# A limit on the bytes outstanding in the load queue, and eleven chunks in the last group

## The diff under test

The last group's 64 tiles come in 11 chunks instead of 8, and the first of them has 12 tiles instead of 20. Ahead of every load SyncE waits for an earlier load to have landed, so that with the new one no more than 52 tiles of 64 KB (3.4 MB) are outstanding, 24 tiles (1.5 MB) in the last group. The order of the loads and the wait for the ring stay. A part of x and u counts as 8 tiles.

```diff
@@ -31,7 +31,7 @@
 PART_TILES = TILES // PARTS
 
 
-GROUPS = [(4, [4] * 16), (3, [6] * 10 + [4]), (1, [20, 15, 10, 7, 5, 3, 3, 1])]
+GROUPS = [(4, [4] * 16), (3, [6] * 10 + [4]), (1, [12, 8, 8, 7, 7, 6, 5, 4, 3, 3, 1])]
 LAST = len(GROUPS) - 1
 
 DIRECT_CHUNKS = 2
@@ -44,6 +44,10 @@
 
 RING_FIRST = [0, 0, GROUPS[0][0] * P * TILES]
 RING = RING_FIRST[LAST] + GROUPS[LAST][0] * P * TILES
+
+
+
+OUTSTANDING = [52, 52, 24]
 
 
 def chunks_of(group):
@@ -57,6 +61,29 @@
 def first_group_chunks_under(columns):
 
     return sum(at < columns for _, _, at, _ in chunks_of(0))
+
+
+def in_order_of_issue():
+
+    loads = []
+    for g, (blocks, counts) in enumerate(GROUPS):
+        for i, (before, count, _, _) in enumerate(chunks_of(g)):
+            if g == 0 and before % PART_TILES == 0:
+                loads.append(("xu", 0, before // PART_TILES, PART_TILES))
+            loads.append(("adj", g, i, count * blocks))
+    return loads
+
+
+def landed_first(n):
+
+
+    loads = in_order_of_issue()
+    left = OUTSTANDING[loads[n][1]] - loads[n][3]
+    for m in range(n - 1, -1, -1):
+        left -= loads[m][3]
+        if left < 0:
+            return loads[m]
+    return None
 
 
 def build(nc, xu, adj, out):
@@ -126,18 +153,22 @@
             return slice(FIRST_BLOCK[g] * D, (FIRST_BLOCK[g] + GROUPS[g][0]) * D)
 
         def sync_program(sp):
-            for g, (blocks, _) in enumerate(GROUPS):
-                for i, (before, count, at, first) in enumerate(chunks_of(g)):
-                    if g == 0 and before % PART_TILES == 0:
-                        part = before // PART_TILES
-                        cols = slice(part * 2 * PART_TILES * D, (part + 1) * 2 * PART_TILES * D)
-                        sp.dma_start(x_and_u[:, cols], xu[part]).then_inc(xu_loaded[part], 16)
-                    width = count * blocks * P
-                    if g == 1:
-
-                        sp.wait_ge(adj_used, first_group_chunks_under(at + width))
-                    block = adj[first:first + width * P].rearrange("(p c) -> p c", p=P)
-                    sp.dma_start(adj_ring[:, at:at + width], block).then_inc(adj_loaded[g][i], 16)
+            for n, (kind, g, i, _) in enumerate(in_order_of_issue()):
+
+                pace = landed_first(n)
+                if pace is not None:
+                    sp.wait_ge(xu_loaded[pace[2]] if pace[0] == "xu" else adj_loaded[pace[1]][pace[2]], 16)
+                if kind == "xu":
+                    cols = slice(i * 2 * PART_TILES * D, (i + 1) * 2 * PART_TILES * D)
+                    sp.dma_start(x_and_u[:, cols], xu[i]).then_inc(xu_loaded[i], 16)
+                    continue
+                _, count, at, first = chunks_of(g)[i]
+                width = count * GROUPS[g][0] * P
+                if g == 1:
+
+                    sp.wait_ge(adj_used, first_group_chunks_under(at + width))
+                block = adj[first:first + width * P].rearrange("(p c) -> p c", p=P)
+                sp.dma_start(adj_ring[:, at:at + width], block).then_inc(adj_loaded[g][i], 16)
 
             sp.wait_ge(normed_ready, LAST + 1)
             sp.dma_start(out[:, group_cols(LAST)], normed[:, group_cols(LAST)]).then_inc(out_stored, 16)
```

## The program it belongs to

```python
# x, u: 8192 x 64 float32; adj: 8192 x 8192 float32
keep = (u >= 0.1).astype(x.dtype)
x_drop = x * keep / (1.0 - 0.1)
y = x + jnp.matmul(adj, x_drop)
out = (y - mean(y, -1)) / sqrt(var(y, -1) + 1e-5)
```

## Where the time went without the edit

| | |
|---|---|
| time, median of 3 runs | 125.99 us (125.33 to 126.14) |
| span of the profiled execution (core 7, the slowest) | 124.1 us |
| spans of all cores in it | 122.0 to 124.1 us |
| TensorE busy | 77.3 us (62%) |
| DMA, mean of the span | 307 GB/s |
| chain that ended last | DMA 53%, SyncE's queue 32%, PE 11% |

### Its profile

One profiled execution on the slowest core, in us unless ns is written; L12 is line 12 of the kernel. 1 busy time (PEld: TensorE's weight loads), 2 busy tenths in 40 slices (PEclk: granted clock), 3 DMA queues, 4 the chain that ended last, 5 costly groups with the idle time before them and its releaser, 6 DMA issues.

```text
span 124.1 us, 938 instructions; the slowest of 8 cores (122.0 to 124.1 us)
## 1 busy us (share of the span) xinstructions
PE 77.3 (62%) x402; PEld 29.6 (24%) x402; DVE 16.1 (13%) x48; ACT 2.2 (2%) x4; POOL 1.1 (1%) x8
## 2 busy tenths in 40 slices
PE   0009935479443676965709887556398674749990
PEld 0002211021110111211101143222042222149990
DVE  0300110302103011030030104300000000100602
ACT  0000000000000000000000003100000000000000
POOL 3000000000000000000000000000000000000000
PEclk9999999958999855599996799999959999986999
DMA  3999999999998999999999999999999999999710
GB/s 70 244 296 283 356 341 300 358 326 371 338 323 316 327 388 322 323 345 356 327 341 327 339 348 345 315 334 348 302 315 345 323 336 349 330 353 306 251 43 11
DMA packets 6627, 38.06 MB, mean 307 GB/s; under 512 B 864, under 2 KB 1504, under 8 KB 3168
## 3 DMA queue, kind: packets, MB, share of 16 engines
q1 hardware_dynamic: 6336, 37.78, 92.2%
q10 hardware_dynamic: 288, 0.23, 0.5%
HBM read 37.75 MB, written 0.26 MB: 306 GB/s over the span
## 4 chain that ended last, share of the span: by engine, by line
DMA 53%; SPq 32%; PE 11%; issue 1%; DVE 1%; ACT 0%
DMA adj_ring<-adj_chunks 53%; SPq L140 24%; PE acc L173 9%; SPq L134 8%; PE back L201 1%; PE back L180 1%; DVE normed L258 0%; ACT std L162 0%; DVE stats L244 0%; PE back L211 0%; DVE mean_var L249 0%; DVE rstd L253 0%
## 5 line engine op out<-in xcount | busy, mean ns | idle before, releaser
L173 PE MATMUL acc<-adj_ring,x_and_u 128*64 128x512 f32 (+2 forms) x376 | 74.0, 541 | 43.9 <-DMA adj_ring<-adj_chunks 43.7
L173 PEld LDWEIGHTS acc<-adj_ring,x_and_u 128*64 128x64 f32 x376 | 26.4, 157 | 90.5 <-DMA adj_ring<-adj_chunks 59.8
L221 DVE SCALAR_TENSOR_TENSOR x_and_u<-x_and_u 128x512 f32<-128x512 f32 x8 | 5.5, 693 | 53.9 <-DMA x_and_u<-xu 53.9
L232 DVE COPY acc_sb<-acc 128x512 f32<-128x512 f32 (+2 forms) x3 | 1.5, 514 | 38.6 <-PE acc L173 38.6
L226 DVE TENSOR_SCALAR x_and_u<-x_and_u 128x512 f32<-128x512 f32 x8 | 3.4, 426 | 0.3
L162 ACT ACT_TABLE_LOAD x1 | 1.3, 1283 | 76.5 <-DVE mean_var L249 76.5
L180 PE MATMUL back<-twofold,acc_sb 128*128 128x64 f32 x16 | 2.4, 281 | 0.0
L180 PEld LDWEIGHTS back<-twofold,acc_sb 128*128 128x128 f32 x16 | 2.0, 191 | 0.8 <-issue 0.8
L237 DVE TENSOR_TENSOR summed<-back,x_and_u 128x256 f32<-128x256 f32 (+1 forms) x2 | 0.8, 392 | 10.0 <-PE back L180 10.0
L258 DVE TENSOR_SCALAR normed<-summed,mean_var,rstd 128x64 f32<-128x64 f32 x7 | 1.7, 311 | 0.1
L162 ACT ACTIVATE std<-mean_var,eps 128x4 f32<-128x4 f32 (+2 forms) x3 | 0.9, 296 | 43.3 <-DVE mean_var L249 43.3
(11 more groups left out here) (6 smaller groups left out, 0.7 us busy)
## 6 DMA issues: line engine op xcount, KB each, us to landing
adj_ring<-adj_chunks SPq DMA_DIRECT2D x16, 1024.0 KB, 28.4
adj_ring<-adj_chunks SPq DMA_DIRECT2D x10, 1152.0 KB, 34.8
x_and_u<-xu SPq DMA_DIRECT2D x8, 512.0 KB, 25.9
adj_ring<-adj_chunks SPq DMA_DIRECT2D x1, 1280.0 KB, 36.6
adj_ring<-adj_chunks SPq DMA_DIRECT2D x1, 960.0 KB, 36.0
adj_ring<-adj_chunks SPq DMA_DIRECT2D x1, 768.0 KB, 35.6
adj_ring<-adj_chunks SPq DMA_DIRECT2D x1, 640.0 KB, 36.3
adj_ring<-adj_chunks SPq DMA_DIRECT2D x1, 448.0 KB, 33.7
```

The source lines that it names most:

```text
L173: return nc.tensor.matmul(acc[g][half * D:(half + 1) * D, 0:cols], drop_tile(t), adj_ring[:, at:at + cols], start=first, stop=last)
L221: nc.vector.scalar_tensor_tensor(out=x_and_u[:, u_cols], in0=x_and_u[:, u_cols], scalar=P_DROP, in1=x_and_u[:, x_cols], op0=ALU.is_ge, op1 ...
L232: nc.vector.tensor_copy(acc_sb[:, 0:blocks * P], acc[g][:, 0:blocks * P]).then_inc(acc_copied, 1)
```

## Forecast, written ahead of the run

The prediction took the kernel to be bound by its loads, with 2.2 us of TensorE backlog behind the last byte. Only the backlog gain counted: 125.99 - 1.2 = 124.8 us, range 123.0 to 126.8 us.

## On the chip

The kernel now needs 5.8% more time.

The changed kernel takes 133.86 us as the median of four runs (132.41 to 135.03), against 126.02 us before: it is slower by 7.8 us. The ratio is 1.058, 95% interval 1.053 to 1.063. The profiled execution has a span of 132.9 us on its slowest core, again core 7 (127.3 to 132.9 us over the cores).

A forecast was written before the change was run, and what follows sets the result against it.

The forecast's parts named there:

- The backlog of TensorE is worth 1.2 us: Last group, slowest core: a 12-tile first chunk cuts TensorE's work behind the last byte from 2.2 to 1.0 us.
- 1.0 us was to stay: End of last group: last small chunk, copy and turning back still stand behind the last byte, 1.0 us.
- 3.4 MB is about 10 us of transfer, enough to hide an issue: Paced loads: 3.4 MB outstanding instead of some 9 MB suffices; pacing moves no byte, counted as nothing.
- The way to a slower kernel: Last group, 1.5 MB limit: queue runs dry with 8 tiles outstanding, several gaps, 127.5 us; slower by over 1%: 0.16.
- the tail behind the last load: End of kernel: statistics and store after TensorE ends, 2.9 us, left alone by the change.
- bring the engines closer together: DMA engines at the end: pacing may keep them closer and shorten the taper; counted as nothing.

## Afterwards

### Why the prediction was wrong

It forecast a small gain, 124.8 us with 123.0 to 126.8, and the kernel took 133.9 us. The main cause is the limit on outstanding bytes: with the eleven chunks and no limit the kernel took 0.996 of the time before, with the limits 1.058. The larger part is the 1.5 MB of the last group, which alone made the kernel take 1.043 times as long as the same chunks without a limit (133.16 and 133.88 against 128.0 us); the smaller is the 3.4 MB over the second group.

**"The backlog of TensorE is worth 1.2 us": at best right in direction, and too large.** The prediction let a smaller first chunk take away most of the matmuls that TensorE still has to do when the last byte has landed. The eleven chunks without a limit gained 0.4% (0 to 0.7%), about 0.5 us. The step took the backlog from the slowest core alone. There the last load landed at 119.4 us and not at about 119, so 1.8 us of TensorE's work stood behind it and not 2.2 us. From the last landing to the end this core needed 4.7 us, the others 4.2 to 4.3 us: on them some 1.3 us stood behind it, of which 1.0 us was to stay, so the chunks had little to remove. Its matmuls ran at a granted clock of 0.50 at 111 to 113 us, where the other seven cores had 1.00; that its excess came from there is likely and not shown.

**"3.4 MB is about 10 us of transfer, enough to hide an issue": this step failed.** It counted nothing for the waits, and took the limit for what is outstanding. But a load goes out only when all of it fits, and a wait ends only when the whole of an earlier load has landed. With chunks of 18 tiles a limit of 52 holds two, 36 tiles (2.36 MB), and when a wait ends 18 tiles are left (1.18 MB, 3.6 us at 331 GB/s). Each load took some 8 us from issue to landing, two at a time: 295 GB/s, and the second group took 41.3 us instead of 39.2. Raising the limit there from 52 to 54 tiles, so that a third load fits, brought it to 38.5 us, and the kernel from 1.024 and 1.031 down to 1.005 of the time before, with 3.4 MB in the last group in both. What the third load changes within the DMA engines isn't shown: their busy share in the second group was 1.00 with two loads (301 GB/s) and with three (332 GB/s).

**The way to a slower kernel was named, and priced too low.** The prediction said that the queue might run dry where the limit falls to 1.5 MB, with only 8 tiles left, and gave 127.5 us. That is what happened: the DMA share on the slowest core was 0.37 at 110 to 111 us and 0.84, 0.83 and 0.77 in later stretches of the last group, which took 17.3 us instead of 12.3. The mis-sized term is the cost of these gaps: 2.7 us in the prediction (127.5 against 124.8), 5.0 us in the last group alone. On the slowest core three waits follow one another there, and each puts the next load's whole way from issue to landing (5.3, 6.2 and 7.0 us) on the path. With the first two groups left without a limit, cutting the last group into chunks of four tiles under the same 1.5 MB took it from 17.9 to 16.6 us, and opening the limit to 3.4 MB for the first six of them to 14.8 us. So some 3 us of it went with the thin waits; what remains above 12.3 us, by the limit itself or by the small loads, is open.

A wait is also only as quick as the slowest of sixteen engines. In the changed kernel the chunk of five tiles was landed by the first engine at 121.7 us and by the last at 125.4 us, and TensorE stood idle for 3.8 us ahead of it. The Trainium skill, DMA: Bandwidth & Descriptors, section "Why a DMA increments its semaphore by 16 and not by 1", states that the engines of one DMA finish independently and that only the full 16 means that all has landed; this trace agrees, with those 3.7 us.

**The range and the tail.** The prediction let the tail behind the last load alone. On six of eight cores of the profiled execution it was 4.2 to 4.3 us, as before; on the other two it was 5.7 us, on the slowest one because TensorE, after waiting 3.8 us for a chunk, did its last 24 matmuls at a granted clock of 0.67, at 108 ns each (2.58 us), where the kernel before had 57 ns (80 in 4.59 us). The range had no room for a loss over 0.8 us; with the dry queue named in the same text it should have had.

### What to carry to other kernels

A limit on outstanding bytes is rounded down to whole loads, so count in tiles, for every load, what is left at the moment a wait ends, after the slowest engine, at the passage from large chunks to small ones above all. Here 18 tiles (1.18 MB, 3.6 us) left at each wait of a group cost 5% of its time and 8 to 18 tiles 30 to 40%, while 24 to 40 tiles cost the first group 1% (70.1 against 69.4 us). This count is not the whole account: with 20 tiles left, in loads of four tiles under a limit of 24, the last group was still 2.5 us longer than before. No cost of a queue some 9 MB deep was seen, and pacing it gained nothing: the best paced kernel took 1.005 of the time before.

### What the runs showed of the hardware

A full DMA share isn't a full rate. With two loads in flight the second group moved 301 GB/s, with three 332 GB/s (core 0, 70 to 105 us; without a limit on the chip of the first 326 GB/s), and the share was 1.00 in each: the time lost lies within the rows and counts as busy. A row of 9 KB took 347 ns at the median in either kernel, but 485 ns on average with two loads and 442 ns with three (core 0). Why some rows then take longer isn't settled.

Rows of 2 KB needn't be slow: with chunks of four tiles one core moved 401 GB/s over two microseconds, and 327 GB/s over the eight that end with them. And unpaced engines drift apart: in the second group a load's sixteen landings were spread over 3.1 us before (core 7, mean) and over 1.5 us with the limit, and the drifting kernel was the faster one. At the end the limit did bring the engines closer together, as the prediction thought it might: the landings of the last load, of a single tile, were spread over 3.7 us before and over 2.0 us in the changed kernel (means of the 8 cores); the group took longer all the same.

On a queue that was running dry (17 small chunks, entry of the last group), the first of the sixteen engines landed its 16 KB 2.15 us after the issue had ended on core 2, and 1.8 to 2.1 us after it on the others. The Trainium skill, DMA: Bandwidth & Descriptors, section "Anatomy of one DMA", gives about 2.0 us as the fixed part of a DMA that GpSimd issues, most of it for the confirmation of the last byte; these loads are SyncE's, and their number, the moving of 16 KB included, is near it.
